# A third buffer for the words of layer 0's one-hot matrices in a graph network kernel

### What does this kernel compute?

```python
def _genconv(h, edge_attr, src, dst, w1, b1, g1, bb1, w2, b2, t):
    msg = jax.nn.relu(h[src] + edge_attr) + EPS_MSG
    m = msg * t
    seg_max = jax.lax.stop_gradient(jax.ops.segment_max(m, dst, num_segments=N))
    ex = jnp.exp(m - seg_max[dst])
    denom = jax.ops.segment_sum(ex, dst, num_segments=N)
    alpha = ex / (denom[dst] + 1e-16)
    agg = jax.ops.segment_sum(msg * alpha, dst, num_segments=N)
    out = h + agg
    z = jax.nn.relu(_layernorm(out @ w1 + b1, g1, bb1))
    return z @ w2 + b2
...
h = _genconv(h, e, src, dst, ...)          # layer 0
for i in range(1, L):                      # layers 1 to 3
    z = jax.nn.relu(_layernorm(h, ln_g[i], ln_b[i]))
    h = h + _genconv(z, e, src, dst, ...)
```

### Which lines change?

The words get a third buffer of their own, in memory that nothing else uses. Three loads are issued at the start instead of two, each later load is the one for matrix n+3 where it was n+2, and the semaphores and indices for the words go by three. The lane patterns keep two buffers.

```diff
+BIT_SLOTS = 3
...
-        bits_now = [shared[:, 0:N_BITS], between[:, N_SHARED + N_AGG:N_SHARED + N_AGG + N_BITS]]
+        bits_now = [shared[:, 0:N_BITS], between[:, N_SHARED + N_AGG:N_SHARED + N_AGG + N_BITS], sb("bits_third", [P, N_BITS])[:, :]]
...
-        bits_landed, off_lane, spread, built = sems("bits_landed", 2), sem("off_lane"), sem("spread"), sem("built")
+        bits_landed, off_lane, spread, built = sems("bits_landed", BIT_SLOTS), sem("off_lane"), sem("spread"), sem("built")
...
-                if n >= 2:
-                    sp.wait_ge(built, (n - 1) * PIECES_1H)
-                sp.dma_start(bits_now[n % 2].bitcast(u8).rearrange("p (r c) -> p r c", c=BANK_COLS),
+                if n >= BIT_SLOTS:
+                    sp.wait_ge(built, (n - BIT_SLOTS + 1) * PIECES_1H)
+                sp.dma_start(bits_now[n % BIT_SLOTS].bitcast(u8).rearrange("p (r c) -> p r c", c=BANK_COLS),
...
-            load_bits(1)
+            for n in range(1, BIT_SLOTS):
+                load_bits(n)
...
-                        if n is not None and n + 2 < NB1H:
-                            load_bits(n + 2)
+                        if n is not None and n + BIT_SLOTS < NB1H:
+                            load_bits(n + BIT_SLOTS)
...
-                    act.wait_ge(bits_landed[n % 2], 16 * (n // 2 + 1))
+                    act.wait_ge(bits_landed[n % BIT_SLOTS], 16 * (n // BIT_SLOTS + 1))
...
-                    dve.wait_ge(bits_landed[n % 2], 16 * (n // 2 + 1))
+                    dve.wait_ge(bits_landed[n % BIT_SLOTS], 16 * (n // BIT_SLOTS + 1))
```

More of the change, by code:

```diff
@@ L361, in load_bits @@
                     sp.wait_ge(z_split, 1)
-                if n >= 2:
-                    sp.wait_ge(built, (n - 1) * PIECES_1H)
-                sp.dma_start(bits_now[n % 2].bitcast(u8).rearrange("p (r c) -> p r c", c=BANK_COLS),
+                if n >= BIT_SLOTS:
+                    sp.wait_ge(built, (n - BIT_SLOTS + 1) * PIECES_1H)
+                sp.dma_start(bits_now[n % BIT_SLOTS].bitcast(u8).rearrange("p (r c) -> p r c", c=BANK_COLS),
                              bits_dram[:, n * BANK_COLS:(n + 1) * BANK_COLS].unsqueeze(0)
-                             .broadcast_to([P, PIECES_1H + 1, BANK_COLS])).then_inc(bits_landed[n % 2], 16)
+                             .broadcast_to([P, PIECES_1H + 1, BANK_COLS])).then_inc(bits_landed[n % BIT_SLOTS], 16)
             def store_part(n, part):
@@ L674, in spread_lanes @@
                 if ks[0] == 0:
-                    act.wait_ge(bits_landed[n % 2], 16 * (n // 2 + 1))
+                    act.wait_ge(bits_landed[n % BIT_SLOTS], 16 * (n // BIT_SLOTS + 1))
                     if n > 0:
                         act.wait_ge(spread, GB * n)
-                    nc.scalar.activation(lane_miss, lane_bytes[n % 2], ACT.Abs, bias=lane_off[:, :]).then_inc(off_lane, 1)
+                    nc.scalar.activation(lane_miss, lane_bytes[n % BIT_SLOTS], ACT.Abs, bias=lane_off[:, :]).then_inc(off_lane, 1)
                     act.wait_ge(off_lane, n + 1)
@@ L999, in build_part @@
                                     lane_bits[n % 2].rearrange("p (k c) -> p k c", k=GB),
-                                    bits_words[n % 2][:, i * BW:(i + 1) * BW].unsqueeze(1).broadcast_to([P, GB, BW]), ALU.bitwise_and)\
+                                    bits_words[n % BIT_SLOTS][:, i * BW:(i + 1) * BW].unsqueeze(1).broadcast_to([P, GB, BW]), ALU.bitwise_and)\
                         .then_inc(built, 1)
```

### What does the profiler show before the change?

The page is one execution under the profiler, slowest core; times in us unless marked ns, Lnnn a source line. Parts: engine busy times, 40 slices in busy tenths (PEclk is TensorE's granted clock), DMA queues, the critical chain, the costliest instruction groups (busy, mean ns, idle before and its releaser), DMA issues.

```text
span 3564.0 us, 49979 instructions
## 1 busy us (share of the span) xinstructions
PE 2685.9 (75%) x19276; PEld 1379.9 (39%) x19276; DVE 2861.8 (80%) x2825; ACT 1771.3 (50%) x2228; POOL 2401.5 (67%) x2477
## 2 busy tenths in 40 slices
PE   3676576766555899989943999999944789998974
PEld 2332232322232444444431444444423444444433
DVE  6798899988955888887875788888885688887986
ACT  3676676665523544454542445554543355444544
POOL 5777676767347777776736777777745777777752
PEclk7787887888757999999956999999965899999985
DMA  5899898988726999999844999999954799999971
GB/s 142 248 275 282 252 286 254 265 252 254 192 64 189 289 296 289 283 289 287 237 99 139 266 288 289 293 297 294 277 123 135 206 282 288 292 295 266 297 185 40
DMA packets 1048366, 853.28 MB, mean 239 GB/s; under 512 B 912954, under 2 KB 938559, under 8 KB 1018368
## 3 DMA queue, kind: packets, MB, share of 16 engines
q1 hardware_dynamic: 940688, 470.61, 52.6%
q10 hardware_dynamic: 27232, 285.62, 21.3%
q0 software_dynamic: 80208, 93.86, 10.6%
HBM read 537.69 MB, written 312.14 MB: 238 GB/s over the span
## 4 chain that ended last, share of the span: by engine, by line
DVE 30%; PE 27%; ACT 10%; SPq 10%; DMA 8%; issue 8%; POOL 7%; DVEq 0%; ACTq 0%; POOLq 0%
PE X L544 21%; SPq L355 7%; DVE decay L903 7%; POOL gath L484 6%; DVE state_all L934 5%; DVE one_hot L998 5%; DVE rows_all L889 4%; DMA keep<-keep_dram 4%; DVE X L908 3%; PE X L525 3%; SPq L345 3%; DMA between<-bits_dram 3%; DVE state_all L918 2%; ACT X L656 2%; ACT msg L654 2%
## 5 line engine op out<-in xcount | busy, mean ns | idle before, releaser
L484 POOL DMA_INDIRECT gath<-z_table,idx x2344 | 2278.0, 972 | 941.6 <-issue 710.7
L544 PE MATMUL X<-one_hot,z_parts 128*64 128x512 fp8e5 x10200 | 1194.8, 396 | 226.4 <-DVE one_hot L998 226.4
L544 PEld LDWEIGHTS X<-one_hot,z_parts 128*64 128x64 bf16 x10200 | 587.6, 114 | 881.8 <-DVE one_hot L998 265.6
L544 PE MATMUL X<-between,z_parts 128*64 128x512 fp8e5 x6300 | 699.8, 381 | 0.0
L525 PE MATMUL X<-attr,enc_edge 128*128 128x512 f32 x824 | 480.5, 712 | 257.3 <-DVE state_all L934 249.7
L666 ACT ACTIVATE decay<-X 128x1024 f32<-128x1024 f32 (+2 forms) x216 | 209.2, 968 | 903.3 <-DVE X L908 786.9
L918 DVE TENSOR_TENSOR_SCAN state_all<-decay,state_all,X 128x1024 f32<-128x1024 f32 (+2 forms) x216 | 468.5, 2169 | 91.3 <-ACT X L671 91.3
L889 DVE STREAM_TRANSPOSE rows_all<-state_all 128x1024 f32<-128x1024 f32 (+3 forms) x432 | 505.7, 1171 | 7.5
L544 PEld LDWEIGHTS X<-between,z_parts 128*64 128x64 bf16 x6300 | 351.9, 110 | 370.2 <-issue 62.2
L903 DVE TENSOR_TENSOR_SCAN decay<-X,decay 128x1023 f32<-128x1023 f32 (+2 forms) x216 | 477.2, 2209 | 7.9 <-DVE decay L901 0.2
L934 DVE TENSOR_TENSOR_SCAN state_all<-decay,state_all,X 128x1024 f32<-128x1024 f32 (+2 forms) x216 | 468.0, 2167 | 0.0
(11 more groups left out here) (157 smaller groups left out, 1561.2 us busy)
## 6 DMA issues: line engine op xcount, KB each, us to landing
rows_table<-rows_all SPq DMA_DIRECT2D x784, 256.0 KB
attr<-attr_t SPq DMA_DIRECT2D x196, 512.0 KB
one_hot<-one_hot_dram ACTq DMA_DIRECT2D x45, 1920.0 KB
between<-one_hot_dram ACTq DMA_DIRECT2D x42, 1920.0 KB
one_hot<-one_hot_dram ACTq DMA_DIRECT2D x45, 1280.0 KB
one_hot_dram<-one_hot SPq DMA_DIRECT2D x29, 1920.0 KB
between<-one_hot_dram ACTq DMA_DIRECT2D x42, 1280.0 KB
gath<-z_table,idx POOLq DMA_INDIRECT x2344
```

The costliest lines, as they stand in the source:

```text
L484: pool.indirect_dma_start(out=gath[s][:, n * F:(n + 1) * F], out_offset=None, in_=z_table, in_offset=bass.IndirectOffsetOnAxis(ap=idx[:, c ...
L544: last = nc.tensor.matmul(x[h * F:(h + 1) * F, BANK:CH], z_parts[:, i * GB + k, third, :], bank[:, i, k, h * BANK:(h + 1) * BANK], start=F ...
```

### What were the times without the change?

| what | value |
|---|---|
| time, median of 3 runs (lowest, highest) | 3556.5 us (3553.41, 3565.63) |
| the profiled execution: its own time, its span | 3565.84 us, 3564.0 us |
| VectorE (DVE) busy over the span | 2861.8 us, 80% |
| TensorE (PE) busy | 2685.9 us, 75% |
| ScalarE (ACT) busy | 1771.3 us, 50% |
| DMA over the span | 853.28 MB, mean 239 GB/s |
| share of DMA from the loads of words in the chain that ended last | 3% |

### What happened to the run time?

Faster: a run takes 1.6% less time than it did.

| what | before | after |
|---|---|---|
| time, median (lowest to highest), 4 runs each on one chip | 3554.95 us (3550.58 to 3565.63) | 3503.78 us (3493.38 to 3510.39) |
| profiled execution: its own time, its span | 3565.84 us, 3564.0 us | 3510.39 us, 3508.6 us |
| first exponential at the end of layer 0's chunks | 981.4 us | 923.2 us |
| VectorE busy over the span | 2861.8 us, 80% | 2860.7 us, 82% |
| DMA | 853.28 MB, mean 239 GB/s | 853.28 MB, mean 243 GB/s |

The ratio is 0.9843, 95% interval 0.981 to 0.9875. The work is the same to the microsecond and the byte. Layer 0's chunks end 58.2 us earlier, and the whole span is 55.4 us shorter, so the three other layers and the node stages took 2.8 us more. The medians of the launches lie 51.2 us apart.

A forecast was written before the change was run, and what follows sets the result against it. The prediction took layer 0 to be bound by VectorE, with the DMA engines full behind it. At most 55 us back, less a fifth for store waits, gave 45 us: 3556.5 - 45 = 3511 us, range 3488 to 3546.

The forecast's parts named there:

- Asked for one chunk ahead of their use: Layer 0, around six odd chosen chunks: words for matrix n+2 requested when matrix n is finished, taking 5.9 to 17.4 us to land.
- every load start at least about 16 us earlier: Layer 0: with three buffers every words' load starts one matrix earlier, at least about 16 us, and the landing times fit.
- VectorE's scan is held up because ScalarE stands in front of its exponentials: Layer 0: ScalarE, waiting for words ahead of its exponentials, held up VectorE's denominator scan for 75.2 us in 7 waits.
- Nearly all of the 109.7 us of waiting goes: Layer 0: ScalarE's 109.7 us in 9 waits for words should nearly all go with the third buffer.
- At most 55 us come back: From 120 to 890 us: VectorE's 680.60 us busy needs 715 us at 95%, so at most 55 of 770 come back.
- A fifth off, for waits on the matrices' stores: Layer 0's dense stretches: VectorE meets some waits for matrices' stores, so a fifth comes off, leaving 45 us saved.
- The words' loads now sit in front of the stores and VectorE waits longer: Layer 0, DMA full: 16 us more store waiting in each of six places, ending near 3577 us; chance of slower 0.06.

### Why was the prediction right, and where it was off?

The prediction was 3511 us in a range of 3488 to 3546; the changed kernel took 3503.78 us, against 3554.95 before.

**Main cause.** Layer 0 builds 29 one-hot matrices, and with two buffers each matrix's words are requested when the matrix two before is finished. Where three matrices follow in three chunks, that is too late for the third: its words landed 13.8 to 17.4 us after the request, and in six places ScalarE stood still for them, 13.2 to 20.2 us each, 109.1 us together. Asking for those six earlier and no others gave the whole gain (3506.32 us, where the kernel before took 3561.11 us in the same series); asking for the other 23 earlier gave nothing (3558.00 us, ratio 1.0002). This is shown by runs.

**"Asked for one chunk ahead of their use": later than that for ScalarE.** In five of the six places ScalarE had begun to wait 3.3 to 5.4 us before the load was even issued; in the first the load came 4.2 us ahead of it. The prediction had every load start at least about 16 us earlier with the third buffer. In the changed kernel these six were issued 27.8 us or more before ScalarE came to the words, and the longest landing took 16.5 us, so the step held with room to spare.

**"VectorE's scan is held up because ScalarE stands in front of its exponentials": right.** VectorE's wait for the exponentials fell from 75.2 to 3.9 us. With two buffers and the loads at their old points of the program, but with the exponentials of the six chunks in question ahead of the lane patterns, the kernel took 3523.17 us beside 3561.11, and layer 0's chunks ended 38.7 us earlier where the third buffer gave 58.2: two thirds of the gain by order alone. In one place ScalarE idled 18.50 us, and for the last 11.7 us of them its exponentials had all that they needed and stood behind the wait. The Trainium skill's page "PSUM — Partial Sum Buffer", section "Engine vs sequencer instructions", says that ScalarE's queue is strictly first in, first out; by that rule a wait costs all that stands behind it, and the trace agrees: VectorE's scan waited 14.15 us for the exponentials in that place.

**"Nearly all of the 109.7 us of waiting goes": right.** All of it went. The prediction read nine waits as one group; three of them were 0.16 to 0.25 us, and six carried 109.1.

**"At most 55 us come back": too low.** Layer 0 gave back 58.2 us in the profiled executions; the medians of the launches differ by 51.2. The bound took VectorE to be busy 95% of the time at best, as in the plain stretches. In the changed kernel it was busy 738.06 us of the 770 from 120 to 890 us, 95.9%, and in one dense stretch it ran almost without gaps: 37.71 us busy of 37.99.

**"A fifth off, for waits on the matrices' stores": the term that failed.** It named the wrong wait. VectorE waited for no matrix's store in layer 0. What came instead was a wait for the scaled messages, 29.1 us before and 42.5 after, 13.4 us more; that this is near the 10 us taken off is luck. And the 10 us came off the wrong figure: the bound of 55 us, taken from the plain stretches, already left VectorE idle 5% of the time. So the sum was 71.3 - 13.4 = 57.9 us where the prediction had 55 - 10 = 45. Along with the new wait TensorE's waits for gathered rows grew, from 62.4 us to 162.5 in the first 1000 us. GpSimd, which issues these gathers, was busy or in the gaps of about 0.3 us between two issues for 769.4 of the 770 us from 120 to 890 us, where it was 725 before; the DMA share in the same stretch rose from 0.92 to 0.97. That the gathers' rate, not the bytes, sets the new wait is likely but not settled: with 25 other gathers taken off GpSimd, and plain loads of the same size by SyncE in their place, layer 0's chunks ended 10.5 us earlier than in the changed kernel and TensorE's waits for gathered rows fell from 103.4 to 26.2 us (120 to 890 us), but the positions of the later gathers changed with it and the whole launch took 3520.97 us.

**"The words' loads now sit in front of the stores and VectorE waits longer", the way to a loss: did not happen.** The loads go out at the same points of the program as before, each for a later matrix; they land in 13.5 us where it was 13.1, and no wait of VectorE for a matrix's store appeared.

### What carries over to other kernels?

How deep a prefetch must be was set here by its worst burst, not by its average: two buffers were enough for 23 of 29 loads, and the other six cost 51 us of 3555. When a wait for data stands in an in-order engine's program ahead of work that something else is waiting for, the wait costs that work too; moving the work ahead of the wait is a repair without memory, here worth two thirds of what the buffer gave. Bound the gain by the idle time of the engine that sets the pace in those very stretches, then look for the next engine that is nearly full: here GpSimd, which had 0.6 of 770 us to spare when the gaps between its issues are counted as taken.

### What did the runs show of the hardware?

Here a gather's time on GpSimd said nothing of when its data landed. The 100 final gathers (25 at the end of each layer) took 0.944 us each (median) on GpSimd in the changed kernel and in the one whose key rows came by plain loads, which gave them other positions. In the changed kernel:

```profile
L501 POOL DMA_INDIRECT between<-rows_table,pos_i x100: 940/944/1077, 932.1 to 3464.0; - x100
...
DMA to landing us min/median/max: 2.4/2.5/3.5
```

and with other positions:

```profile
L508 POOL DMA_INDIRECT between<-rows_table,pos_i x100: 940/944/1185, 922.5 to 3464.5; - x100
...
DMA to landing us min/median/max: 3.5/9.3/14.8
```

The program changes only the positions of these gathers, and the data took nearly four times as long to land. While layer 0's 25 were issued the DMA share was 0.82 at 38 GB/s, where the changed kernel had 0.22 at 58 GB/s. By the program a node whose key is not found takes the one row of zeros, so many of the other positions may point at one row; that this is what slows the landing was not tried. The Trainium skill's "Perfetto Trace Analysis", section "DMA Instruction — SWDGE (GPSIMD)", says that the profiled end of such an instruction is the last descriptor written, not the data moved; the rows agree, with 0.944 us in both kernels and landings of 2.5 and 9.3 us.
